# Reordering the head of a fused cross-attention and expert kernel: table load, token rows, value products, row normalisation

### What does this kernel compute?

```python
x = layer_norm(ctx, ln1_w, ln1_b)
lat = layer_norm(layernorm(tokens), ln2_w, ln2_b)
lat = lat * (1.0 + cond[:, None, :]) + cond[:, None, :]
q = jnp.einsum('bld,ed->ble', lat, Wq)
kv = jnp.einsum('bld,ed->ble', jnp.concatenate((x, lat), axis=-2), Wkv)
k, v = jnp.split(kv, 2, axis=-1)
logits = jnp.einsum('bhqd,bhkd->bhqk', q * attn_scale, k * attn_scale)
out = jnp.einsum('bhqk,bhkd->bhqd', softmax(logits), v)
tokens = tokens + out.transpose(0, 2, 1, 3).reshape(b, n2, INNER) @ Wo.T
# then: tokens + experts(layernorm(tokens)) + shared(layernorm(tokens))
```

### Which lines change?

ScalarE issues one exponential on a constant as its first activation. It, and no longer GpSimd, copies the token rows. The normalisation of ScalarE's rows of the second half comes ahead of the copies of the value products and of the columns. The first value products come after maxima 0 and 1, not ahead of the turning of rows; the second ones after maxima 8 and 9, not 4 and 5; the halves of the value weights from maximum 11 on, not 8. Four filler matmuls on TensorE become two before `queries(0)`, two more stand after `keys(1, 0)` where they stood before it, and one padded maximum is no longer padded. The folding of `t2` moves from ScalarE's copies at the end of the head into the first pair's third tile.

```diff
-BUSY = (9, 2, 4, 2)
+BUSY = (9, 2, 2, 2)
-VALUE_PRODUCTS_AFTER = {4: range(0, 2), 5: range(2, 4)}
-VALUE_HALVES = range(8, 14)
-PADDED = range(1, 5)
+VALUE_PRODUCTS_AFTER = {0: (0, range(0, 2)), 1: (0, range(2, 4)), 8: (1, range(0, 2)), 9: (1, range(2, 4))}
+VALUE_HALVES = (11, 12, 13, 14, 15, 15)
+PADDED = range(2, 5)
@@ gpsimd
-            pool.wait_ge(rows_ready, 1)
-            nc.gpsimd.tensor_copy(rows_in[:, 0:LATS, 1:D], normed2[:, :, 1:D]).then_inc(token_rows, 1)
@@ scalar
             act.wait_ge(consts_done, 1)
+            nc.scalar.activation(warm[:], minus_one[:], ACT.Exp)
             keys_out(0, 0)
...
             nc.scalar.activation(lat_t[:], misc[:, i, 0:SX], ACT.Identity, scale=q_affine[:, 0:1], bias=q_affine[:, 1:2]).then_inc(emptied[i], 1)
+            act.wait_ge(rows_ready, 1)
+            nc.scalar.activation(rows_in[:, 0:LATS, 1:D], normed2[:, :, 1:D], ACT.Copy).then_inc(token_rows, 1)
             take(("q", 0), lambda m: [(q[:], m[:, 0:SX])])
...
             for j in range(2):
                 cols_high_copy(j)
+            act.wait_ge(rstd_done, 3)
+            normalise(1)
             for j in range(2):
                 value_weights_out(j)
             for j in range(2):
                 cols_copy(j)
-            act.wait_ge(rstd_done, 3)
-            normalise(1)
-            value_weights_out(2)
             for j in range(2, COL_CHUNKS):
                 cols_high_copy(j)
+            value_weights_out(2)
             value_weights_out(3)
             for j in range(2, COL_CHUNKS):
                 cols_copy(j)
+            rows_high(0)
             value_weights_out(4)
-            rows_high(0)
             value_weights_out(5)
-            fold(t2, lat_w[:], lat_b[:], t2_done)
             value_weights_out(6)
             rows_high(1)
...
                         split_high(SPLIT_AT.index((p, k)))
+                    if (p, k) == (0, 2):
+                        fold(t2, lat_w[:], lat_b[:], t2_done)
@@ tensor
             keep_busy(BUSY[2])
             queries(0)
-            keep_busy(BUSY[3])
             pe.wait_ge(t2k_done, 1)
             keys(1, 0)
+            keep_busy(BUSY[3])
             weigh(0)
-            value_products(0, range(4))
...
                 maxima(0, j, j in PADDED)
                 if j in VALUE_PRODUCTS_AFTER:
-                    value_products(1, VALUE_PRODUCTS_AFTER[j])
-                if j in VALUE_HALVES:
-                    value_weights(VALUE_PARTS + VALUE_HALVES.index(j) // 2, VALUE_HALVES.index(j) % 2)
+                    value_products(*VALUE_PRODUCTS_AFTER[j])
+                for n, after in enumerate(VALUE_HALVES):
+                    if j == after:
+                        value_weights(VALUE_PARTS + n // 2, n % 2)
```

### What did one profiled run look like?

The page is one execution under the profiler, slowest core; times in us unless marked ns, Lnnn a source line. Parts: engine busy times, 40 slices in busy tenths (PEclk is TensorE's granted clock), DMA queues, the critical chain, the costliest instruction groups (busy, mean ns, idle before and its releaser), DMA issues.

```text
span 287.3 us, 4352 instructions; the slowest of 8 cores (285.9 to 287.3 us)
## 1 busy us (share of the span) xinstructions
PE 280.0 (97%) x1457; PEld 228.2 (79%) x1457; DVE 164.9 (57%) x363; ACT 187.1 (65%) x373; POOL 203.6 (71%) x214
## 2 busy tenths in 40 slices
PE   7998999999999999999999999999999999999996
PEld 5876777678877888788778877887788788688995
DVE  3788256556664655566546664666456606547663
ACT  0786976576668657875686568656866797743551
POOL 4975896567887739778777877767787979922562
DMA  6800001100000000300000000002300000000000
GB/s 138 288 4 0 1 0 65 74 0 2 0 0 2 0 1 0 139 0 1 1 2 0 0 2 1 0 2 87 132 2 0 0 0 5 1 0 0 2 0 21
DMA packets 2404, 7.01 MB, mean 24 GB/s; under 512 B 397, under 2 KB 974, under 8 KB 2254
## 3 DMA queue, kind: packets, MB, share of 16 engines
q1 hardware_dynamic: 2094, 6.53, 7.1%
q10 hardware_dynamic: 288, 0.20, 0.3%
HBM read 6.60 MB, written 0.13 MB: 23 GB/s over the span
## 4 chain that ended last, share of the span: by engine, by line
PE 90%; DVE 3%; issue 2%; POOL 2%; DMA 1%; ACT 1%; POOLq 0%; DVEq 0%; ACTq 0%
PE score L1021 11%; PE score L1023 10%; PE score L1022 10%; PE o_ps L1021 10%; PE o_ps L1023 9%; PE o_ps L1022 9%; PE misc L1103 7%; PE misc L1085 3%; PE misc L1164 2%; PE misc L1163 2%; PE o_ps L1210 2%; PE o_ps L1045 1%; PE misc L1101 1%; PE misc L1057 1%; PE misc L1102 1%
## 5 line engine op out<-in xcount | busy, mean ns | idle before, releaser
L498 POOL TENSOR_TENSOR p_lo<-p,p_hi 128x512 fp32r<-128x512 f32 (+1 forms) x116 | 150.8, 1303 | 54.1 <-ACT p_hi L570 44.1
L569 ACT ACTIVATE p<-score 128x512 f32<-128x512 f32 (+1 forms) x120 | 72.1, 601 | 68.5 <-PE score L1023 67.9
L794 DVE TENSOR_REDUCE part_max<-misc 128x1 f32<-128x418 f32 (+1 forms) x128 | 76.7, 637 | 32.4 <-PE misc L1103 21.9
L570 ACT ACTIVATE p_hi<-score 128x512 fp32r<-128x512 f32 (+1 forms) x120 | 71.4, 595 | 0.0
L1021 PE MATMUL o_ps<-p_hi,keys_split 128*128 128x512 f32 (+1 forms) x120 | 51.1, 426 | 0.4 <-POOL p_lo L498 0.3
L1021 PE MATMUL score<-g_hi,keys_split 128*128 128x512 f32 (+1 forms) x120 | 47.8, 399 | 0.6 <-DVE g_hi L805 0.5
L1023 PE MATMUL o_ps<-p_lo,keys_split 128*128 128x512 f32 (+1 forms) x120 | 47.4, 395 | 0.0
L1023 PE MATMUL score<-g_lo,keys_split 128*128 128x512 f32 (+1 forms) x120 | 47.3, 394 | 0.0
L1022 PE MATMUL o_ps<-p_hi,keys_split 128*128 128x512 f32 (+1 forms) x120 | 47.3, 394 | 0.0
L1022 PE MATMUL score<-g_hi,keys_split 128*128 128x512 f32 (+1 forms) x120 | 47.2, 393 | 0.0
L1103 PE MATMUL misc<-keys_split,g_hi 128*128 128x418 f32 (+1 forms) x96 | 32.4, 402 | 0.1
(11 more groups left out here) (229 smaller groups left out, 426.9 us busy)
## 6 DMA issues: line engine op xcount, KB each, us to landing
early<-in_units SPq DMA_DIRECT2D x2, 960.0 KB, 5.3
early<-in_units SPq DMA_DIRECT2D x1, 1536.0 KB, 7.4
early<-in_ctx SPq DMA_DIRECT2D x2, 384.0 KB, 5.9
early<-in_wv SPq DMA_DIRECT2D x2, 256.0 KB, 7.0
early<-in_wo_t SPq DMA_DIRECT2D x2, 256.0 KB, 8.6
early<-in_wk_t SPq DMA_DIRECT2D x1, 448.0 KB, 9.0
early<-in_wq_t SPq DMA_DIRECT2D x1, 448.0 KB, 9.3
head<-in_head ACTq DMA_DIRECT2D x1, 130.5 KB, 3.6
```

The source lines that it names most:

```text
L498: nc.gpsimd.tensor_tensor(p_lo[0:k, n % RP, :], p32[0:k, n % R32, :], p_hi[0:k, n % RP, :].bitcast(F32), ALU.subtract).then_inc(lows_done, 1)
L569: nc.scalar.activation(p32[0:k, n % R32, :], score[0:k, n % SBANKS, :], ACT.Exp)
L570: nc.scalar.activation(p_hi[0:k, n % RP, :], score[0:k, n % SBANKS, :], ACT.Exp).then_inc(exps_done, 1)
L794: nc.vector.tensor_reduce(part_max[:, part, c:c + 1], misc[:, i, 0:width], AX.X, ALU.max).then_inc(emptied[i], 1)
```

### What were the times without the change?

| | value |
|---|---|
| median of 3 runs | 289.13 us |
| profiled execution, its own time | 289.05 us |
| profiled execution, span of the slowest core | 287.3 us |
| spans of the 8 cores | 285.9 to 287.3 us |
| TensorE busy | 280.0 us (97%) |
| GpSimd busy | 203.6 us (71%) |
| ScalarE busy | 187.1 us (65%) |
| VectorE busy | 164.9 us (57%) |
| chain that ended last | PE 90%, DVE 3%, issue 2%, POOL 2%, DMA 1%, ACT 1% |

### Faster or slower?

The kernel needs nearly the same time, 0.34% more.

| | before | changed |
|---|---|---|
| median, 22 runs each, side by side | 289.16 us | 289.84 us |
| ratio, 95% interval | | 1.0034 (1.0018 to 1.0050) |
| profiled execution, its own time | 289.05 us | 289.58 us |
| span of the slowest core | 287.3 us | 287.8 us |
| mean span of the 8 cores | 286.5 us | 287.3 us |

The account below looks back on a forecast made before the run. The prediction took TensorE to bound the kernel from the first scores on. A shift 1.2 us earlier and a 0.5 us stall from the folding gave 289.13 - 1.2 + 0.5 = 288.4 us, range 287.5 to 289.4.

Parts of the forecast that it names:

- That TensorE bounds all that follows, so the head's gain or loss counts in full: From the first scores on: TensorE runs almost without a gap, so the gain is how much earlier the first pair's shift comes.
- That the first maximum comes 0.75 us earlier: Start of the maxima: the column copy at 14.01 us follows the copies of the weighed queries and moves about 0.75 us.
- That the turning of rows starts 1 us earlier once the first products no longer stand ahead of it: Head, ahead of the maxima: turning starts near 12.3 instead of 13.32 us, then bounded by ScalarE's normalised rows.
- That the gaps between the maxima shrink by half of 1.0 us: VectorE's sixteen reductions: they need 9.7 us and took 10.73; half of the 1.0 us was expected back.
- The rival that TensorE paces the maxima, with 289.8 us: Maxima 8 to 15: head gains only 0.3 us, folding costs 1.0 us; chance of slower by over 0.2% was 0.15.
- That the folding, moved ahead of the second pair's key copy, costs 0.5 us: First pair: about 1.0 us of folding ahead of a key copy with 0.5 us slack stalls TensorE about 0.5 us.

Follow-up runs that it names:

- the start of the change alone: Kernel before with exponential table first, token rows by ScalarE, two fillers ahead of the queries and two behind the second keys: 289.26 us, ratio 0.9999.

### Why was the prediction wrong?

The main cause: the change moves the first value products of TensorE out of a wait for ScalarE's normalised rows that existed anyway, into the chain of sixteen maxima on which the first scores wait. With only these products put back ahead of the turning of rows, the kernel took 289.08 us (ratio to before 1.0003, interval 0.9991 to 1.0015), where the whole change took 289.84 us (1.0034, interval 1.0018 to 1.0050). In the traces the move adds 1.19 us to the maxima and brings their start forward by only 0.2 us.

- **That TensorE bounds all that follows, so the head's gain or loss counts in full: right.** From the second pair's shift to the third's takes 27.92 us in both kernels, and the shift of the first pair comes later by 0.64 us in the mean of 8 cores.
- **That the first maximum comes 0.75 us earlier: right on the core read, too large for the kernel.** The slowest core had 15.21 us before and 14.42 us after. But from the first token statistics to the first maximum the mean over the cores fell only from 10.51 to 10.12 us. The four fillers that held TensorE until 10.1 us on that core, the slowest of the eight, were done by 7.8 us on another core of the same run.
- **That the turning of rows starts 1 us earlier once the first products no longer stand ahead of it: wrong as a gain from that move.** On the core read it did start at 12.27 us and not at 13.32, but 0.70 of these 1.05 us are ScalarE's normalised rows, which came earlier. On six of the eight cores these rows came last before the change too, and the turning began 0.14 us behind them with the products in place. Taken away, the products left idle time. Timeline of ScalarE and TensorE, core 1, first two lines before the change, last two after it:

```profile
10.75 1.26 ACT L604 ACTIVATE early<-early,shrunk,rstd 128x127 f32<-128x127 f32 x3 [0.54 <-POOL shrunk L462]
12.15 1.06 PE L1064 MATMUL score<-ident,early 128*128 128x128 f32 x8 [0.24 <-ACT early L604]
10.27 1.26 ACT L600 ACTIVATE early<-early,shrunk,rstd 128x127 f32<-128x127 f32 x3 [0.79 <-POOL shrunk L458]
11.68 1.07 PE L1064 MATMUL score<-ident,early 128*128 128x128 f32 x8 [0.97 <-ACT early L600]
```

  With the products back in the changed kernel the first maximum came 0.2 us later, not 1 us.
- **That the gaps between the maxima shrink by half of 1.0 us: wrong, and the step that failed.** It was said that the products now lie where TensorE has a lead over VectorE. It has none behind maxima 0 and 1, since these are the first, and next to none behind 8 and 9: the matmul of maximum 8 waits for the third column copy, which ends at 19.73 us, and is done at 20.24 us, 0.2 us before VectorE takes it up. VectorE needs a matmul every 0.61 us, and behind a group of products its reductions started 0.9 to 1.3 us after the one before. The idle times were 0.39, 0.62, 0.31 and 0.45 us, and the maxima took 11.64 us in place of 10.78. Without the first two of these groups they took 10.45 us, so these two cost 1.19 us, and the rest of the new order gains 0.33 us of the 0.5 us that were forecast.
- **The rival that TensorE paces the maxima, with 289.8 us: right that TensorE paces them, but the number agrees with the measured 289.84 us by luck.** It had the packed work behind maxima 8 to 15, a head that still gains 0.3 us, and 1.0 us for the folding. The runs show most of the loss behind maxima 0 and 1, a head that loses 0.64 us, and 0.14 us for the folding.
- **Not in the sum: the halves of the value weights ahead of the shift.** Three of them stand between the last maximum's matmul and the shift now, and VectorE's cast of the shift waits 0.91 us and not 0.66. With one of them moved behind the shift it was 0.66 us again, which prices that term at 0.25 us.
- **That the folding, moved ahead of the second pair's key copy, costs 0.5 us: mis-sized, it costs 0.14 us.** The key copy was taken to be needed by the first matmuls of the second pair's weighing. It is needed only by the second half of them. Timeline of TensorE and ScalarE in the changed kernel:

```profile
37.10 0.47 ACT L534 ACTIVATE early<-misc 128x384 f32<-128x384 f32 x1
...
37.12 0.70 PE L1085 MATMUL misc<-q,context_keys 64*128 64x256 f32 x4
37.66 0.68 PE L1085 MATMUL misc<-q,early 64*128 64x256 f32 x4
```

  The copy ends at 37.57 us while the first half runs, and the second half, which reads `early`, starts at 37.66 us. With the folding put back into the head the way from the first shift to the second took 29.57 us, as before the change, against 29.71 us.

In the traces, in the mean of the cores, the first maximum comes 0.39 us earlier, the maxima take 0.86 us longer, the step to the shift 0.25 us and the first pair 0.14 us longer: +0.86 us in all. There is a second part, which the profiled execution doesn't hold. Of the 20 compared executions of the changed kernel 16 lie at 289.4 to 290.1 us, mean 289.7 us, and four at 291.5 to 292.6 us. No execution of the kernel before that was compared with them lies above 289.5 us. So of the 1.0 us some 0.6 us are in every execution and the rest comes from those four. With the folding put back, an execution of such an upper group was profiled: one core had stood idle 1.39 us ahead of the turning, where the first products used to be, and then ran its maxima at a granted clock of 0.50, in 14.05 us. In each of the four of the changed kernel exactly one core has a mean granted clock of 0.988 and a span of 289.7 to 290.8 us, while the others stay at 288.3 us or less; the core with the half clock above has 0.988 and 290.2 us. So each of these four was held up by the clock of one core. That the idle time ahead of the turning brings it down is likely but not shown, as none of the four was profiled, and other cores were idle there as long without a fall. The counts speak for it: with the first products behind maxima 0 and 1 (the changed kernel, that with the folding put back, and that with the shift ahead of the last value weights) 12 of 42 compared executions took 291.5 us or more, each with at least one core at 0.988, and with these products ahead of the turning (the kernel before, the start of the change alone on it, and the changed kernel with these products put back) none of 88 took more than 290.5 us. With the first products put back, eleven of twelve times lay below 289.8 us and the last at 290.42 us.

The start of the change is not at fault. Alone on the kernel before it gave 289.26 us, ratio 0.9999 (0.9989 to 1.0009), with the first maximum 0.2 us nearer to the token statistics.

### What carries over to other kernels?

Work that lies ahead of a wait which something else ends costs little there (0.2 us here). Before it is moved, read which release comes last on every core, not on the slowest alone. A chain that runs producer, small buffer, consumer has no lead to spend at its first steps, so filling work belongs behind those steps or in a wait ahead of them. And the orders of two engines that hand buffers to each other are one decision: with only TensorE's order of the value work put back, the kernel took 293.28 us, more than before (289.4 us) or after the change (289.84 us).

### What did the runs show of the hardware?

- An idle time of TensorE of 1.39 us on one core and 1.65 us on another was followed by a granted clock of half, for about 7 us (14.2 to 21.0 us on the one, 18.9 to 25.8 us on the other), though TensorE was busy again by then. In the changed kernel with TensorE's order of the value work put back alone, six of the eight cores had a mean clock below 1.000 and the maxima took 14.23 us, not 10.78. The Trainium skill, "TensorE: Matmul & The Clock Gate", section "What's actually happening", has two levels, 1.2 and 2.4 GHz, which activity moves the engine between; the 1.00 and 0.50 of these stretches agree. Not every such idle time is followed by a fall: one core of the profiled execution of the changed kernel was idle 1.75 us ahead of the turning, and its clock stayed at 1.000.
- Early in the program the granted clock reads 1.00 and yet the rate of matmuls differs: four fillers of 512 columns took 2.06 us on one core and 1.18 us on another of the same run. The rows don't say why.
- The table load took 1.28 us before and after the change. The Trainium skill, "ScalarE: Activation LUTs", section "What ACT_TABLE_LOAD costs", gives about 1283 ns for it, and the trace agrees. Ahead of the first input's work it was free, but it gained little on the way to the maxima. On one core of the changed kernel ScalarE had its keys out at 9.50 us and then stood idle 1.57 us until GpSimd's row statistics released the normalisation.
